# Matmuls on constants at the start of a one-expert stage and between its transposes

**Profile.** How to read it: one execution, slowest core, us unless ns; L and a number is a source line. 1 busy time by engine, 2 the same in 40 slices (tenths; PEclk the granted TensorE clock), 3 DMA queues, 4 the chain that set the end, 5 groups by cost and what they waited for, 6 DMA issues and landing times. The chain is left out here.

```text
span 1208.9 us, 24383 instructions
## 1 busy us (share of the span) xinstructions
PE 809.3 (67%) x8708; PEld 639.4 (53%) x8708; DVE 568.1 (47%) x1809; ACT 351.6 (29%) x891; POOL 596.0 (49%) x586
## 2 busy tenths in 40 slices
PE   2556767606789999566567667155888469768882
PEld 2445656504456666455346455154776347647772
DVE  7643421246546666587343312364443356444432
ACT  2211211105923333323112211022444234224441
POOL 0378888840046767102788888401666300036671
PEclk9999976757879999685559967655999879569996
DMA  7943333370000000029533333752111300601125
GB/s 234 230 105 47 47 46 46 43 159 12 1 2 1 0 0 1 2 93 227 138 45 47 48 47 41 148 165 91 43 47 45 96 8 0 224 25 45 45 47 155
DMA packets 115842, 86.01 MB, mean 71 GB/s; under 512 B 17778, under 2 KB 106100, under 8 KB 115124
## 3 DMA queue, kind: packets, MB, share of 16 engines
q1 hardware_dynamic: 86196, 55.89, 16.6%
q0 software_dynamic: 29568, 29.12, 14.4%
HBM read 50.70 MB, written 34.28 MB: 70 GB/s over the span
## 5 line engine op out<-in xcount | busy, mean ns | idle before, releaser
L841 POOL DMA_INDIRECT sum<-s_y,s_index x128 | 204.8, 1600 | 39.0 <-issue 35.4
L1472 POOL DMA_INDIRECT s_xs<-normed,s_source x78 | 76.9, 986 | 187.8 <-DVE s_target L1557 164.7
L820 POOL DMA_INDIRECT s_got<-dispatch,s_index x128 | 127.0, 993 | 49.3 <-issue 35.6
L1486 POOL DMA_INDIRECT token_out<-s_y,s_target x78 | 77.0, 987 | 74.7 <-DVE s_y L1591 59.5
L572 DVE TENSOR_TENSOR s_y<-banks,s_weight 128x512 f32<-128x512 f32 x32 | 22.1, 691 | 150.9 <-POOLq L838 130.1
L1627 ACT ACTIVATE s_h_t<-banks,s_current 128x128 f32<-128x128 f32 x312 | 88.9, 372 | 7.9 <-PE banks L1730 7.6
L1744 PE MATMUL banks<-s_experts,s_h_t 128*128 x624 | 85.9, 280 | 2.9 <-DVE s_y L1591 2.7
L1730 PE MATMUL banks<-s_xs_t,s_current 128*128 128x128 f32 x624 | 87.3, 286 | 0.5 <-ACT s_xs_t L1620 0.5
L1730 PEld LDWEIGHTS banks<-s_xs_t,s_current 128*128 128x128 f32 x624 | 81.4, 203 | 5.0 <-ACT s_xs_t L1620 5.0
L1744 PEld LDWEIGHTS banks<-s_experts,s_h_t 128*128 128x128 f32 x624 | 75.7, 191 | 6.7 <-issue 4.7
L743 PE MATMUL banks<-s_gate_up,s_got_t 128*128 128x128 f32 x256 | 56.9, 392 | 22.0 <-ACT s_got_t L638 22.0
(11 more groups left out here) (276 smaller groups left out, 1825.5 us busy)
## 6 DMA issues: line engine op xcount, KB each, us to landing
sum<-zeros SPq DMA_DIRECT2D x4, 2048.0 KB, 13.1
s_experts<-in_L_ffn_in SPq DMA_DIRECT2D x2, 2068.0 KB, 9.5
s_gate_up<-in_L_ffn_gate_up SPq DMA_DIRECT2D x2, 2048.0 KB, 8.7
dispatch<-s_xn SPq DMA_DIRECT2D x8, 512.0 KB, 8.6
s_down<-in_L_ffn_down SPq DMA_DIRECT2D x4, 1024.0 KB, 11.4
s_xn<-sum SPq DMA_DIRECT2D x8, 512.0 KB, 6.4
s_xn_t<-sum SPq DMA_DIRECT2D x8, 512.0 KB, 6.9
normed<-s_xn SPq DMA_DIRECT2D x8, 512.0 KB, 3.8
```

Source lines behind the costliest of these rows:

```text
L820: pool.indirect_dma_start(got[:, step % RING, n % GROUP, :], None, dispatch, bass.IndirectOffsetOnAxis(ap=index[:, n:n + 1], axis=0)).then ...
L841: pool.indirect_dma_start(sums[expert % 2], bass.IndirectOffsetOnAxis(ap=index[:, c:c + 1], axis=0), y[:, step % 2, c % GROUP, :], None, c ...
L1472: pool.indirect_dma_start(xs[:, n % XRING, :], None, normed, bass.IndirectOffsetOnAxis(ap=source[:, n:n + 1], axis=0)).then_inc(gathered[n ...
L1486: pool.indirect_dma_start(dram["token_out"], bass.IndirectOffsetOnAxis(ap=target[:, n:n + 1], axis=0), y[:, n % RING, :], None).then_inc(r ...
```

**Starting point.**

| | us |
|---|---|
| median of 3 runs | 1209.06 (1205.55 to 1213.02) |
| the profiled execution | 1210.65 |
| its span | 1208.9 |
| PE (TensorE) busy in the span | 809.3 (67%) |
| DVE (VectorE) busy | 568.1 (47%) |
| POOL (GpSimd) busy | 596.0 (49%) |
| mean granted TensorE clock | 0.816 |

**Reference program.**

```python
x = x + 0.5 * _L1_ffn_ref(_layernorm(x), ...)      # twice, with retention between

def _L1_ffn_ref(x, router_w, router_b, w1, b1, w2, b2, game_emb):
    logits = jnp.einsum('bsh,he->bse', x, router_w) + router_b     # h = 128, e = 8
    expert_idx = jnp.argmax(logits, axis=-1)
    for e in range(8):
        mask = (expert_idx == e)[..., None]
        sel = x + 0.1 * game_emb[e]
        h = gelu(jnp.einsum('bsh,hi->bsi', sel, w1[e]) + b1[e])     # i = 512
        y = jnp.einsum('bsi,ih->bsh', h, w2[e]) + b2[e]
        out = jnp.where(mask, y, out)
    return out
```

**Change tried.** A tile of 512 bfloat16 ones per partition is set once at the beginning. In each one-expert stage TensorE multiplies constants by it and writes to PSUM bank 7, which nothing reads before the experts' loop writes it anew: eight such matmuls ahead of the stage's first wait, and two in each of the 8 groups, between the transposes of the group and the router matmuls of the group before it.

```diff
+        self.filler_bf = self.sbuf("filler_bf", [P, BANK], BF16)
...
+            nc.vector.memset(m.filler_bf[:], 1.0).then_inc(derived, 1)
...
+        filler_bank = m.banks[:, 7, :]
...
             @block.tensor
             def _(pe):
+
+                def fill(count):
+
+                    for _ in range(count):
+                        nc.tensor.matmul(filler_bank, m.ones_bf[:], m.filler_bf[:], start=True, stop=True)
+
+                fill(8)
                 pe.wait_ge(small_loaded, ONE + SMALL)
...
                     transposed(i)
+                    fill(2)
                     if i:
                         routed(i - 1)
                 routed(GROUPS - 1)
```

**Predicted.** The prediction took TensorE at the lower clock to bound the front of the two one-expert stages. A raised clock would save 5 to 6 us a stage, 10 to 12 in two: 1209 - 10 = 1199 us, between 1189 and 1219 us.

**After the run.** The edit hardly moved the run time (-0.49%).

| | us |
|---|---|
| before, median of 20 runs | 1211.17 (1205.55 to 1214.58) |
| after, median of 20 runs | 1204.55 (1195.81 to 1212.34) |
| ratio | 0.9951, 95% interval 0.9928 to 0.9975 |
| the profiled execution after, its span | 1209.09, 1207.3 |

The change makes the kernel 0.5% faster, 6.6 us of 1211. The spread is part of the result: ten of the 20 times after lie between 1195.81 and 1203.31 us (their median is 1200.1), nine between 1209.04 and 1212.34 (median 1209.9), and one lies between the two groups. The times before cover 9 us without two such groups, the times after 16.5 us, and the median of the 20 times after lies between the groups, where only one execution ran. The profiled execution is of the upper group.

What follows compares the result with a forecast made beforehand.

Steps and rivals of the forecast that it cites:

- TensorE bounds the front, and the front is on the path: Front of both one-expert stages: TensorE works without a gap at clock 0.50, while VectorE waits 12.4 us for the logits.
- The size of the front at the upper clock: Each one-expert stage: router matmuls and transposes some 11 us, with 4 us of fillers 15, against 20 to 22 us.
- Eight fillers probably raise the clock in the first stage, and two a group keep it there: First one-expert stage: eight dense matmuls ahead of the first tile probably raise the clock, two a group should keep it.
- eight matmuls hold the clock in the second stage: Wait of 5.4 us ahead of the second stage's first tile: eight dense matmuls there should keep the clock from falling.
- The slower side: Both fronts: clock stays lower, sixteen fillers add 7 to 10 us each, about 1225 us; slower by over 1%, chance 0.21.

**Why the prediction missed the size.**

The prediction had the right bound and the right sign, and in the first stage the right mechanism; it named 10 us where 6.6 were measured, 0.8% against 0.5%. The front below is a one-expert stage's transposes and router matmuls, from the first tile to the last router matmul; the fillers are the matmuls on constants, eight ahead of the first tile and two in each of its 8 groups. Point by point:

- TensorE bounds the front, and the front is on the path: right. With the fillers in the first of the two stages alone the front fell from 20.1 to 14.4 us and the kernel from 1211.49 to 1204.98 us, so 5.7 us of front were 6.5 us of kernel (5.1 to 8.6 by the interval).
- The size of the front at the upper clock, 15 us with the fillers in it: right, 14.4 us. The parts fit too when they are counted from one start to the next: sixteen fillers 3.5 us (0.43 us for two) against the 4 of the forecast, the rest 10.9 us against 11.
- Eight fillers probably raise the clock in the first stage, and two a group keep it there: borne out. The first front rose to the upper clock and kept it to within half a microsecond of its end in all five traces of kernels with both in that stage. With the eight alone the clock rose and fell again 2.7 us into the front, which took 19.3 us, in the one execution of that kernel that was traced.
- **The step that failed: eight matmuls hold the clock in the second stage.** The clock is still at its upper level there when they run, so they take 1.9 us instead of the 3.4 of the first stage, and cover a third of the 5.4 us for which TensorE had waited there in the kernel before: TensorE is idle 1.9 us ahead of them and 1.6 to 1.8 us between them and the first tile. The prediction's own estimate, half of 0.43 to 0.65 us for each at 2.4 GHz, gave 1.7 to 2.6 us for eight, and was not set against that wait. In all three traces of the changed kernel the clock fell 0.8 to 1.8 us after the first tile, and in that of the kernel with the eight alone 1.3 us after it. In one of the three it came back 3.4 us later, the front took 15.9 us and the kernel 1200.55 us; in the other two it stayed down, the front took 26 us, and the kernel 1209.09 and 1213.27 us.
- The slower side, a front at the lower clock with sixteen fillers in it, was forecast at 7 to 10 us more a stage. It was 5.9 (26.1 against 20.1 us) where the first 1.6 us still ran at the upper clock, and 6.6 (26.8 us) with the two a group alone, where all of the front ran at the lower. It came in the second stage of some executions, not in both stages of all.
- Two slips changed nothing: the row of 1032 to 1033 us, with a mean clock of 0.90, puts the fall in the kernel before at 1032.8 us, not 1032.9; and the named time is 0.8% faster, a change within 1%, while the highest chance, 0.41, stood on faster by over 1%.

The main cause of the 0.5% is thus a gain in the first stage, worth 6.5 us by itself and seen in every execution that was traced, and in the second a gain or a loss from one execution to the next, whose median is about nothing: the whole change took 1204.55 us, and the first stage's part alone 1204.98. Covering the wait shows what the second stage could give: with sixteen fillers instead of eight ahead of the second stage, and nothing else changed, TensorE reached the first tile without a pause, the clock stayed up, the second front took 14.4 us in the traced execution, and the kernel 1199.29 us (1197.15 to 1202.09), 0.990 of the time before (0.988 to 0.992). That this is the time predicted for the change is in part luck: it is 12.2 us less than the 1211.49 us measured beside it, and 1199 was 10 us less than 1209. Whether it is the closed gap or the doubled work ahead of the front that keeps the clock was not separated.

What decides whether the fallen clock comes back in a given execution stays open. In the execution where it did, it had fallen earlier in the front (0.8 us after the first tile, against 1.6 and 1.8 us), and TensorE then ran transposes and fillers for some 2.6 us before its first 8-column matmuls; in the other two those came 1.0 to 1.2 us after the fall. That alone does not decide it: in the kernel with the two a group and no eight, both fronts began at the lower clock with the same 3.5 us of transposes and fillers ahead of their first 8-column matmuls, and the clock rose 3.9 us into the first and never in the second. The Trainium skill, "TensorE: Matmul & The Clock Gate", section "What's actually happening", says that the same kernel sees different numbers of slow matmuls at its start from run to run, by the phase of the chip's activity monitor. The traces agree that the moment differs from run to run: the fall came 0.8, 1.6 and 1.8 us after the first tile of the second front in three executions of the same kernel. That a phase sets it, no trace here shows.

**What to carry to other kernels.**

Size a filler by the time that it must cover at the clock that it will find, not by a count: the same eight matmuls took 3.4 us at 1.2 GHz and 1.9 us at 2.4 GHz, where they left 1.6 us open ahead of the first tile. Sixteen in the second stage closed that, which was worth about 5 us of median and most of the spread. A filler inside a stage paid where the clock was up (a front of 14.4 us against 20.1), and cost its length where it was not (26.1 and 26.8 us), so make sure first that the clock is up when the stage begins. When a change acts on the clock, look at the spread of the times and at two or three traces: one profiled execution showed one front risen and one fallen, and was only half of the story.

**What the hardware showed that was not expected.**

- The clock can fall under a TensorE that is busy without a gap: in the kernel with the eight fillers ahead of the first tile alone it fell from 1.00 to 0.50 near 805 us, amid transposes and 8-column router matmuls that had left no idle time since the first tile 2.7 us earlier. A busy share of 100% in a row did not keep the clock there.
- With two 512-column matmuls in each group of four transposes and eight router matmuls, a clock that had risen just ahead of the first tile or within the front stayed up to the front's end, or to within half a microsecond of it, in all seven such fronts that were traced, and so did one that sixteen fillers had kept up to the first tile. They did not hold a clock that was up at the first tile behind 1.6 to 1.8 us of idle time (it fell 0.8 to 1.8 us later in three of three traces), and they raised it from the lower level in only one of the two fronts of the kernel that had these alone.
- At the upper clock the stream of transposes and router matmuls took little more than half the time: 1.29 us a group against 2.45, from one start to the next. The busy times of the same groups, 13.2 against 22.4 us, show less of it, as neighbouring matmuls overlap in them, and the more so at the upper clock: eight router matmuls are 0.95 us of busy time and 0.81 us from their start to that of the next transposes.
